# A two-layer channel mix: TensorE as four 64x64 tiles, blocks of 1024 rows by 64 columns, two blocks' layers by turns

## The edit

The partitions are now 2 halves of 16 channels by 4 rows (E = 4). A block is 1024 rows by 64 columns, and there are eight. A group has 8 matrices for each half and side, that is 32 matmuls of 64x64 with 64 moving columns, given in turn to four tiles of the array (two row halves by two column halves). The group's output fills 1024 elements of each partition, as before, in two parts of a PSUM slot. K of layer 1 of a block goes by turns with K of layer 0 of the next, and the two Q phases of a block by turns with a lag of two groups. The spread row matrices stay in SBUF for four blocks; the column matrices are in rings of three groups. The copy or add of a Q group is two instructions. VectorE now also builds the first eight row pieces, GpSimd two of the column pieces.

```diff
-P = 128
+P = 64
+FULL = 128
+SIDES = FULL // P
...
-SIDE = 128
-PAIRS = SIDE // SB
+ROWS = TB
+HALF = ROWS // SIDES
+PAIRS = 32
+COLS = PAIRS * SB
 GROUP = 8
-GROUPS = SIDE // GROUP
+GROUPS = COLS // GROUP
 GROUP_PAIRS = GROUP // SB
-STEP = 32
-STEP_GROUPS = STEP // GROUP
-STEP_PAIRS = STEP // SB
-ROUNDS = SIDE // STEP
 SLOTS = 3
-RINGS = 2
-K_SLOTS = 8
+K_RING = 3
+LAG = 2
+PIECE = 16
 FIRSTS = RANK + 1
-DEPTHS = {"dve": 3, "pool": 3}
+DEPTHS = {"dve": 4, "pool": 3}
 WARMUPS = 20
-PARTS = 2
-EXTRA = 8
 AHEAD = 5
-LENT = 57
-PHASES = (("k", 0), ("q", 0), ("q", 1), ("k", 1))
...
+    SHARES = FULL // M
+    BANDS = HALVES // SIDES
+    ACROSS = STRIPS // PAIRS
+    BLOCKS = [(band, across) for band in range(BANDS) for across in range(ACROSS)]
+    N = len(BLOCKS)
+    BLOCK_SHARES = COLS // PIECE
+    assert x.shape[2] == 1 and GROUPS * GROUP == HALF and SIDES * GROUP == PIECE
+    SEQ = []
+    for n in range(N + 1):
+        for c in range(GROUPS):
+            SEQ += [("k0", n, c)] * (n < N) + [("k1", n - 1, c)] * (n > 0)
+        for g in range((GROUPS + LAG) * (n < N)):
+            SEQ += [("q0", n, g)] * (g < GROUPS) + [("q1", n, g - LAG)] * (g >= LAG)
+    AT = {group: i for i, group in enumerate(SEQ)}
+    LEAVES_BY = {"k0": "act", "q1": "act", "q0": "dve", "k1": "dve"}
+    LEFT = {b: {group: i for i, group in enumerate(g for g in SEQ if LEAVES_BY[g[0]] == b)} for b in ("act", "dve")}
+    LAYER = {"k0": 0, "q0": 0, "q1": 1, "k1": 1}
+    def chunk(kind, n, c):
+        return c if (n % 2 == 0) == (kind == "k0") else GROUPS - 1 - c
...
+    rows = lambda band, layer: [("rows", (band, layer, g)) for g in range(GROUPS)]
+    first_rows = rows(0, 0)
     items = {
+        "dve": [("piece", (0, 0)), *first_rows[:5], ("piece", (1, 0)), *first_rows[5:]],
+        "pool": rows(0, 1) + [("piece", (0, 1)), ("piece", (1, 1))] + [
+            ("rows", (1, layer, g)) for g in range(GROUPS) for layer in range(LAYERS)],
     }
+    KEPT = {(0, 1): 0, (1, 1): 1}
...
+        x_tile = sb("x_tile", [FULL, 2, PAIRS, ROWS, SB])
+        y_tile = sb("y_tile", [FULL, PAIRS + GROUP_PAIRS, ROWS, SB])
+        q_mats = sb("q_mats", [FULL, LAYERS, GROUPS, SIDES, GROUP, M, E])
+        k_mats = sb("k_mats", [FULL, LAYERS, K_RING, GROUP, M, E])
+        q_table = sb("q_table", [FULL, LAYERS, GROUPS, PIECE, M])
+        k_table = sb("k_table", [FULL, LAYERS, COLS, M])
...
+        prod = ctx.enter_context(nc.psum_tensor("prod", [FULL, SLOTS, SIDES, GROUP * HALF], F32))
...
+        def k_ready(eng, layer, n, c):
+            i = number(n, c)
+            if i >= K_RING:
+                eng.wait_ge(*done(("k0", "k1")[layer], *divmod(i - K_RING, GROUPS)))
+            if layer == 0 and n == 0:
+                eng.wait_ge(sent, BLOCK_SHARES)
+                if c >= GROUPS // 2:
+                    eng.wait_ge(sent_copied, 1)
             else:
+                eng.wait_ge(k_loaded[layer], (n + layer) * SIDES * 16)
...
+        def targets(kind, n, g):
+            slot = AT[kind, n, g] % SLOTS
+            if kind in ("k0", "k1"):
+                there = (y_chunk, x_chunk)[LAYER[kind]](n, chunk(kind, n, g))
+                return [(there, prod[:, slot, :, :].rearrange("p a (r k w) -> p k (a r) w", k=GROUP_PAIRS, w=SB))]
+            there = (y_tile[:, y_first(n):y_first(n) + PAIRS, :, :], x_tile[:, n % 2, :, :, :])[LAYER[kind]]
+            return [(there[:, :, a * HALF + g * GROUP:a * HALF + (g + 1) * GROUP, :],
+                     prod[:, slot, a, :].rearrange("p (r k w) -> p k r w", r=GROUP, w=SB)) for a in range(SIDES)]
...
+            def load_x(n, at):
+                if n >= 2:
+                    sp.wait_ge(stored[at], (n - 1) * 16)
+                elif n == 1 and at < LENT:
+                    sp.wait_ge(built["dve"], len(items["dve"]))
+                    sp.wait_ge(saved[0, 0], 16)
+                    sp.wait_ge(saved[1, 0], 16)
+                sp.dma_start(x_chunk(n, at), strips(x, n, at)).then_inc(x_loaded[at], 16)
+            def store(n, c):
+                at = chunk("k1", n, c)
+                sp.wait_ge(*evacuated("k1", n, c))
+                sp.dma_start(strips(out, n, at), x_chunk(n, at)).then_inc(stored[at], 16)
...
+            more_factors(3)
+            for n in range(1, N + 1):
+                for c in range(GROUPS):
+                    store(n - 1, c)
+                    if n > 1 and c % 4 == 3:
+                        more_factors(1)
+                if n == 1:
+                    save((0, 1))
+                    save((1, 1))
+                if n + 1 < N:
+                    load_columns(0, n + 1)
+                if n < N:
+                    load_columns(1, n)
+                    for i, at in enumerate(in_order(n + 1) * (n + 1 < N)):
+                        load_x(n + 1, at)
+                        if i % 2:
+                            more_factors(1)
             for c in range(GROUPS):
+                sp.wait_ge(stored[c], N * 16)
...
+            build_more(GROUPS)
+            for n in range(1, N):
+                k_spread(n, 0)
+                k_spread(n, 2)
+                if n == BANDS * ACROSS // 2:
+                    q_spread(1)
+                    q_spread(3)
+                build_more(1 if n == 1 else 2)
+                k_spread(n, 4)
+                k_spread(n, 6)
+                if n == BANDS * ACROSS // 2:
+                    for g in range(4, GROUPS):
+                        q_spread(g)
+                build_more(1 if n == 1 else 0)
+                build_more(4)
...
+            def add(kind, n, g):
+                if g == 0:
+                    dve.wait_ge(*evacuated({"q0": "k0", "k1": "q1"}[kind], n, GROUPS - 1))
+                dve.wait_ge(*done(kind, n, g))
+                for there, some in targets(kind, n, g):
+                    last = dve.tensor_tensor(there, some, there, ALU.add)
+                last.then_inc(left["dve"], 1)
...
+            make(dve, "dve", 1)
+            k_spread(0, 0, 3)
+            k_spread(0, 0, 4)
+            make(dve, "dve", 2)
+            k_spread(0, 0, 5)
+            k_spread(0, 0, 6)
+            q_spread(0, 0)
+            make(dve, "dve", 3)
+            k_spread(0, 0, 7)
+            q_spread(0, 1)
+            q_spread(0, 2)
+            for g in range(3, 5):
+                make(dve, "dve", g + 1)
+                q_spread(0, g)
+            for n in range(N + 1):
+                if n:
+                    for c in range(GROUPS):
+                        add("k1", n - 1, c)
+                        if c + K_RING < GROUPS:
+                            k_spread(1, n - 1, c + K_RING)
+                if n == N:
+                    break
+                for g in range(GROUPS):
+                    add("q0", n, g)
+                    if n == 0 and g < 4:
+                        make(dve, "dve", 6 + g)
+                        if g:
+                            q_spread(0, 4 + g)
+                    if n == ACROSS - 1:
+                        q_spread(1, g)
+                    if 4 < g:
+                        k_spread(1, n, g - 5)
...
+            def spread(target, source):
+                for e in range(E):
+                    last = act.activation(target[:, :, :, e], source, ACT.Copy, scale=same_e[:, e:e + 1])
+                return last
...
+            def copy(kind, n, g):
+                act.wait_ge(*done(kind, n, g))
+                for there, some in targets(kind, n, g):
+                    last = act.activation(there, some, ACT.Copy)
+                last.then_inc(left["act"], 1)
...
+            for n in range(N):
+                for c in range(GROUPS):
+                    copy("k0", n, c)
+                    if n == 0 and c % 2:
+                        q_spread(0, c // 2)
+                    if n and c % 2 == 0 and c + K_RING < GROUPS:
+                        k_spread(n, c + K_RING)
+                for g in range(GROUPS):
+                    if n == 0 and g < 4:
+                        q_spread(0, 4 + g)
+                    copy("q1", n, g)
+                    if n == ACROSS - 1 and g in (0, 2):
+                        q_spread(1, g)
+                    if g == 6 and n + 1 < N:
+                        k_spread(n + 1, 1)
...
+            for i, (kind, n, g) in enumerate(SEQ):
+                layer, slot = LAYER[kind], i % SLOTS
+                if layer == 0:
+                    src = x_tile[:, n % 2, :, :, :]
+                else:
+                    src = y_tile[:, y_first(n):y_first(n) + PAIRS, :, :]
+                if kind in ("k0", "k1"):
+                    pe.wait_ge(*k_filled_for(layer, n, g))
+                else:
+                    pe.wait_ge(q_filled[layer], n // ACROSS * GROUPS + g + 1)
+                if kind == "k0":
+                    pe.wait_ge(x_loaded[chunk(kind, n, g)], (n + 1) * 16)
+                if kind == "q1":
+                    pe.wait_ge(*evacuated("q0", n, g))
+                if i >= SLOTS:
```

(170 more changed lines are left out.)

368 lines of the change are left out of this document (120 added, 248 removed).

## The computation

```python
def layer(x, w, qw1, qw2, kw1, kw2, qdd, kdd):        # M = 16 channels, I = 2
    ret = einsum('BGMTS,GMN->BGNTS', x, w + eye(M))
    hq = einsum('BGMTS,BTGIM->BGITS', x, qw1)
    ret = ret + einsum('BGITS,BTGIM->BGMTS', hq, qw2)     # a 16x16 matrix for each row t
    hk = einsum('BGMTS,BSGIM->BGITS', x, kw1)
    ret = ret + einsum('BGITS,BSGIM->BGMTS', hk, kw2)     # a 16x16 matrix for each column s
    return ret + x * qdd[t] + x * kdd[s]
```

## Where the time went without the edit

| | before |
|---|---|
| median of 3 runs, us | 490.79 (490.25 to 493.99) |
| profiled execution, its own time, us | 491.26 |
| its span, us | 489.5 |
| PE busy, us (share) | 475.0 (97%) |
| VectorE, ScalarE, GpSimd busy, us | 349.7, 296.5, 153.5 |
| share of the chain of waits that is PE | 86% |
| DMA bytes, MB (mean GB/s) | 86.48 (177) |

### Its profile

The page is one execution under the profiler, slowest core; times in us unless marked ns, Lnnn a source line. Parts: engine busy times, 40 slices in busy tenths (PEclk is TensorE's granted clock), DMA queues, the critical chain, the costliest instruction groups (busy, mean ns, idle before and its releaser), DMA issues.

```text
span 489.5 us, 9905 instructions; the slowest of 8 cores (485.8 to 489.5 us)
## 1 busy us (share of the span) xinstructions
PE 475.0 (97%) x4144; PEld 472.6 (97%) x4144; DVE 349.7 (71%) x252; ACT 296.5 (61%) x379; POOL 153.5 (31%) x181
## 2 busy tenths in 40 slices
PE   7879999999999999999999999999999999999995
PEld 7879999999999999999999999999999999999994
DVE  5843789978894488954788468954879458885584
ACT  1525986569745696558955586256834576355830
POOL 0365999800000199999100023001310022100310
PEclk9979999999999999999999999999999999999999
DMA  7898522438999923337999960000999940000599
GB/s 192 209 301 247 100 72 72 110 98 238 321 322 324 306 81 115 99 103 208 317 318 316 319 202 1 1 1 2 301 308 306 324 137 1 2 1 1 140 267 282
DMA packets 86380, 86.48 MB, mean 177 GB/s; under 512 B 8512, under 2 KB 82240, under 8 KB 86336
## 3 DMA queue, kind: packets, MB, share of 16 engines
q1 hardware_dynamic: 85760, 85.71, 60.5%
q10 hardware_dynamic: 576, 0.14, 0.2%
HBM read 51.76 MB, written 34.08 MB: 175 GB/s over the span
## 4 chain that ended last, share of the span: by engine, by line
PE 86%; ACT 5%; DMA 5%; issue 1%; DVE 1%; SPq 0%; ACTq 0%; DVEq 0%
PE prod L580 86%; ACT ring L513 5%; DMA tile<-x_tiles 2%; DMA columns<-tile 1%; DMA k_table<-columns 1%; DMA tile<-k_factors 1%; DVE ring L459 1%; SPq L375 0%; ACTq L331 0%; DVE tile L466 0%; DVE tile L236 0%; SPq L345 0%; DVE tile L249 0%; DVE tile L251 0%; DVE tile L234 0%
## 5 line engine op out<-in xcount | busy, mean ns | idle before, releaser
L580 PEld LDWEIGHTS prod<-tile,ring 128*128 128x128 f32 x4096 | 464.6, 189 | 8.5 <-DVE ring L459 4.9
L580 PE MATMUL prod<-tile,ring 128*128 128x128 f32 x4096 | 466.3, 274 | 6.6 <-DVE ring L459 4.3
L523 ACT ACTIVATE tile<-prod 128x1024 f32<-128x1024 f32 x128 | 131.0, 1023 | 142.2 <-PE prod L580 142.2
L470 DVE TENSOR_TENSOR tile<-prod,tile 128x1024 f32<-128x1024 f32 x125 | 152.8, 1222 | 79.4 <-PE prod L580 75.9
L459 DVE TENSOR_TENSOR ring<-k_table,mask 128x2048 f32<-128x2048 f32 (+1 forms) x47 | 90.0, 1940 | 25.2 <-PE prod L580 23.5
L459 DVE TENSOR_TENSOR ring<-q_table,mask 128x2048 f32<-128x2048 f32 (+1 forms) x48 | 91.2, 1924 | 21.3 <-PE prod L580 21.3
L513 ACT ACTIVATE ring<-q_table,same_e 128x384 f32<-128x384 f32 (+1 forms) x128 | 84.7, 858 | 11.0 <-PE prod L580 8.6
L513 ACT ACTIVATE ring<-k_table,same_e 128x384 f32<-128x384 f32 (+1 forms) x120 | 79.7, 864 | 7.7 <-PE prod L580 7.7
L234 POOL TENSOR_TENSOR pool_diag<-same_m,pool_factors 128x256 f32<-128x256 f32 x32 | 20.6, 645 | 106.8 <-DMA pool_factors<-q_factors 103.1
L451 POOL TENSOR_TENSOR ring<-q_table,same_e 128x1024 f32<-128x1024 f32 x8 | 15.6, 1955 | 111.6 <-PE prod L580 111.6
L451 POOL TENSOR_TENSOR ring<-k_table,same_e 128x1024 f32<-128x1024 f32 x7 | 13.7, 1958 | 94.0 <-PE prod L580 94.0
(11 more groups left out here) (21 smaller groups left out, 15.6 us busy)
## 6 DMA issues: line engine op xcount, KB each, us to landing
tile<-x_tiles SPq DMA_DIRECT2D x64, 512.0 KB, 9.6
out_tiles<-tile SPq DMA_DIRECT2D x61, 512.0 KB, 9.8
pool_factors<-q_factors SPq DMA_DIRECT2D x32, 280.0 KB, 3.0
k_table<-columns SPq DMA_DIRECT2D x60, 128.0 KB, 3.8
out_tiles<-tile SPq DMA_DIRECT2D x6, 256.0 KB, 5.2
tile<-k_factors SPq DMA_DIRECT2D x28, 35.0 KB, 2.7
columns<-tile SPq DMA_DIRECT2D x4, 128.0 KB, 2.2
tile<-k_factors ACTq DMA_DIRECT2D x4, 35.0 KB, 2.9
```

The source lines that it names most:

```text
L470: dve.tensor_tensor(there, products(tile, p, b), there, ALU.add).then_inc(dve_evac, 1)
L523: act.activation(tile_of(tile, p, b), products(tile, p, b), ACT.Copy).then_inc(act_evac, 1)
L580: last = pe.matmul(prod[:, g % SLOTS, j, :], ring[:, step % RINGS, slot * GROUP + j, :, :].rearrange("p n e -> p (n e)"), cols, start=True ...
```

## Timing with the edit

Run time went up by 25.1%.

| | before | after |
|---|---|---|
| median, us | 491.09 (4 runs, 490.25 to 493.99) | 614.2 (4 runs, 613.78 to 618.35) |
| ratio | | 1.2513, 95% interval 1.2438 to 1.2587 |
| spans of the eight cores, us | 485.8 to 489.5 | 596.2 to 616.5 |
| mean granted clock | 0.991 to 0.999 | 0.822 to 0.875 |
| TensorE busy, us | 475.0 | 366.6 |

The account below looks back on a forecast made before the run. TensorE, DMA and VectorE were taken as nearly level limits after the change: first block 65 us, seven blocks at 37 us (259), last K phase 14, head and tail of transfers 12, sum 350 us, range 300 to 430.

Parts of the forecast that it names:

- TensorE bounds the kernel before, with slack elsewhere: Kernel before: TensorE limits everywhere, 4096 matmul records filling 466.3 us with 6.6 us of waits; VectorE and ScalarE have slack.
- 16384 records at 56 ns in one stream: TensorE after the change: 917 us in one stream, 229 us in four; 30 to 36 us a block expected, 37 us taken.
- The slower way: TensorE's four tiles overlap less than twice, as weight loads or issue bind: about 550 us; slower by over 1%, chance 0.13.
- The other engines as near limits: Per block, VectorE needs 26 us for adds and spreading, DMA 34 us for 86 MB in all, nearly level with TensorE.
- The first block 65 us: First block: VectorE builds ten pieces, about 40 us, ahead of or between its adds; 65 us with adds and spreads.

## Looking back

### Why the prediction was wrong

The main cause of the measured 614.2 us (forecast: 350, range 300 to 430, and faster than the 491 us of the kernel before) is the supply of TensorE's instructions. A record here is one weight load with its matmul; an fp32 matmul is two of them. The change turns 4096 records into 16384, so TensorE's instructions come in 129 fetches of 16 KB, 128 records each, instead of 33. What one fetch brings is run in about 2 us at full clock, but in quiet stretches fetches start 3.8 us apart (median), and beside heavy data traffic 6.6 us apart. In between TensorE stands still. 128 intervals at the quiet 3.77 us are 483 us; those of the slowest core add up to 595 us of its 616.5. Two kernels show it most plainly. With only every other matmul, each on twice the columns, the same columns went through the array and the kernel took 432.0 us. With the missing records put back with 4 columns each, it took 625.0 us.

- **TensorE bounds the kernel before, with slack elsewhere**: right. 475.0 of 489.5 us were busy, and a record started every 111 to 112 ns.
- **16384 records at 56 ns in one stream, so 229 us in four streams, 30 to 36 us a block with imperfect overlap, 37 us with the other engines as near limits**: the overlap was right, and the step from it to the block's time is what failed. Within bursts at full clock a record takes 15.0 ns, so the four tiles together run 3.7 times as fast as one stream at 56 ns, and the 2048 records of a block of data are 31 us. But the sum took that pace as TensorE's whole cost and put the fetching of instructions at nothing. A block of data needs 16 fetches; the starts of layer 1's K stage lie 62 to 78 us apart, 72 us in the mean, not 37. Seven such blocks are 506 us in place of 259, and that is 247 of the 267 us by which the profiled 616.5 us exceed the forecast. The page of the kernel before had the count (33 fetches, each run in 14 us), but no row showed how fast fetches can follow each other; what could be seen was that the change asks for them up to seven times as often.
- **The slower way: loads or issue of so many small instructions bind, effective overlap under two, about 550 us, 13%**: nearest to what happened in kind and time, and in effect the overlap was 1.6 (a block of 115 us in one stream took 72). The mechanism was another. Within bursts the four tiles overlapped as forecast; the engine stood still between bursts, for 273 us in all.
- **The other engines as near limits, VectorE 26 us a block, DMA 34 us a block**: sizes right in the sum, roles wrong. The adds took 1224 and 685 ns (1222 and 689 assumed), a spread of 512 elements 678 ns (485 assumed), the data were 85.7 MB. In the chain of waits VectorE has 6% and DMA 4%. Data traffic matters in another way: it delays the fetches. With three quarters of the later loads and of the stores left out, the kernel took 563.9 us, 50 us less.
- **The first block 65 us**: layer 1's first K stage began at 87.7 us. It was late in part for the same reason: between 69 and 88 us the chain of waits has 6 us of pauses.

The clock looked like a suspect, since it fell from 0.99 to between 0.82 and 0.88. It is not what costs: with 32 columns in place of 64 the granted clock was 0.52 to 0.54, a record took 26.7 ns in place of 15, and the kernel took 621.4 us, 1% more. At half clock the 128 records of a fetch run in 3.4 us, which still fits between two fetches in a quiet stretch.

The Trainium skill's page "Runtime: NRT & Kernel Launch", section "Instruction fetch mechanics", says that instructions are refilled in 16 KiB blocks of 256 and that crossing a block's border is mostly hidden, as dispatch is slower than the refill. By that rule there would be hardly any pauses. The trace agrees on the size (129 packets of 16,384 bytes, bursts of 128 loads and 128 matmuls), and for the kernel before, where 128 records take 14 us, also on the hiding. For the kernel after it differs, and the measurement decides: 256 instructions are run in 2 us, and from one fetch's start to the next pass 3.8.

What stays open is why it is 3.8 us. The start times fit one fetch at a time, each asked for as a burst begins: 1.2 us from the burst's start to the fetch's, 1.1 us of transfer, 1.4 us to the next burst; and in the kernel before, too, one fetch starts for about every 256 instructions run. But no run changed the way instructions are fetched, so this is a reading of the trace and not shown by a change.

### What to carry to other kernels

Before cutting matmuls into tiles, count instructions. Here 256 TensorE instructions had to last about 3.8 us in quiet stretches and 6.6 us beside heavy traffic to leave no pause, that is some 30 ns and some 52 ns for a load with its matmul. Four tiles of 64 columns took 15 ns and so ran dry; with 128 columns they took 28.8 ns and the kernel was faster than before (432.0 us, with half of the products left out). An fp32 matmul counts twice. Pauses called "issue" that come at a fixed count of instructions, each ended by one 16 KB instruction packet on the DMA engines, are the sign of it.

### What the runs showed of the hardware

- A weight load with its matmul gets hardly shorter once the moving columns are fewer than the stationary's. With a 128-wide stationary it took 111.7 ns at full clock with 64 moving columns, as with 128, and 213 ns at half clock with 64 and with 32; with 64 wide in four tiles 14.6 ns with 32 columns, 15.0 with 64, 28.8 with 128. The Trainium skill's page "TensorE: Matmul & The Clock Gate", section "LDWEIGHTS (loading the stationary operand)", gives a load as its columns over 1.2, in ns. For 128 columns that is 107 ns, an estimate by that page. The 111.7 ns measured from one record to the next at full clock agree within 5%; at half clock the 213 ns measured do not, and the measurement decides.
- A TensorE that is always busy can stay at the lower clock. In the kernel before with each matmul split in two, seven cores had a granted clock of 0.50 for 1762 us with TensorE 100% busy, and the eighth had 0.999 and took 929.9 us; in another execution of the same kernel two cores were at 0.50 and six at full clock. Split in four, all eight had 0.502 and took 3508 to 3510 us. As the same work ran at either level, what decides between them is not shown.
- Four 64x64 tiles at half clock took 26.7 ns a record with 32 and with 64 columns, 53.3 with 128. At full clock the same are 14.6, 15.0 and 28.8 ns, a little more than half.
- A fetch of 256 TensorE instructions (one packet of 16,384 bytes) took 1.1 us to transfer, and in quiet stretches fetches started 3.8 us apart in the median both where the instructions ran in 2 us (four tiles of 64 columns, full clock) and where they ran in 3.4 us (32 columns, half clock).
